# Local attention: the queries' norms move from a VectorE product into the scale of the exponentials

## The diff under test

The norms of the queries are no longer multiplied into the rotated tile; VectorE multiplies the keys alone (512 of 1024 columns). The queries' norms reach the softmax as a scale of each row: ScalarE computes exp(scale * score + bias), with the norm as the scale operand and the negated maximum times the norm as the bias. That product (128 x 8) is a new operation of the pool engine, between the maxima of both halves and the exponentials. The turn of the queries waits for the two sums of the rotation, and only the turn of the keys waits for the product. The norms are kept for three tiles instead of two. In the pool engine's program, the second half of a tile's norms moves behind the other stream's first half. Two marks of finished residual sums share a semaphore.

```diff
--- before.py
+++ after.py
@@ -247,7 +247,7 @@
         self.small = sb("small" + s, [P, 8])
         self.rstd = sb("rstd" + s, [P, TILES])
         self.ss = sb("ss" + s, [P, 2, 16])
-        self.rn = sb("rn" + s, [P, 2, 16])
+        self.rn = sb("rn" + s, [P, 3, 16])
         self.mx = sb("mx" + s, [P, 2, 4])
         self.nm = sb("nm" + s, [P, 2, 4])
         self.sums_of = sb("sums_of" + s, [P, 2, HEADS])
@@ -290,16 +290,16 @@
         self.squares = marks("squares", [(l, t, j) for l, t in LT for j in range(2)])
         self.sums = marks("sums", [(l, t, j) for l, t in LT for j in range(2)])
         self.norms = marks("norms", [(l, t, j) for l, t in LT for j in range(2)])
+        self.scaled_maxima = marks("scaled_maxima", LT)
         self.first_added = marks("first_added", LT)
         self.rotated = marks("rotated", LT)
         self.second_added = marks("second_added", LT)
         self.biased = marks("biased", ["A", ("B", 0), ("B", 1), "C", "D"])
-        self.ffn_added = marks("ffn_added", ["B"])
+        self.ffn_added = self.finished = marks("residual_added", ["B", "D"])
         self.spectra = marks("spectra", ["C qk", "C vw"])
         self.peak = marks("peak", ["C", "D"])
         self.selection_exps = marks("selection_exps", ["C", "D"])
         self.selection = marks("selection", ["C", "D"])
-        self.finished = marks("finished", ["D"])
         self.chosen = marks("chosen", ["D"])
         self.row_gates = marks("row_gates", ["D"])
         self.mask_scaled = marks("mask_scaled", ["A"])
@@ -793,7 +793,8 @@
                                     turn(st, (name, l, r), lambda n: st.t1[r % 2][:, n // 2, (2 * j + n % 2) * P:(2 * j + n % 2 + 1) * P], ring=st.U)
 
                                 if 0 <= r < TILES:
-                                    pe.wait_ge(*st.rotated.done((l, r)))
+                                    pe.wait_ge(*st.first_added.done((l, r)))
+                                    pe.wait_ge(*st.second_added.done((l, r)))
                                     turn_rotated(0, "B tq")
                                 if i < TILES:
                                     product(st, ("B qk", l, i, 1), [(tile(hT, i), wqkv[:, 512:1024])], ring=st.Q)
@@ -802,6 +803,7 @@
                                         pe.wait_ge(*st.R.emptied(("B s", l, u, e)))
                                         turn(st, ("B p", l, u, e), lambda n: st.probs[:, e, n * P:(n + 1) * P], ring=st.R)
                                 if 0 <= r < TILES:
+                                    pe.wait_ge(*st.rotated.done((l, r)))
                                     turn_rotated(1, "B tk")
                                 yield ("B turns", l, i)
                                 if 0 <= u < TILES:
@@ -1092,10 +1094,11 @@
 
                                 def exponentials(e):
                                     key = ("B s", l, u, e)
-                                    act.wait_ge(*st.maxima.done(("B", l, 2 * u + e)))
+                                    act.wait_ge(*st.scaled_maxima.done((l, u)))
                                     for n in range(4):
+                                        at = 8 * (n // 2) + 2 * (n % 2) + e
                                         last = nc.scalar.activation(st.probs[:, e, n * P:(n + 1) * P], st.R.bank(key)[:, n * P:(n + 1) * P],
-                                                                    ACT.Exp, bias=st.nm[:, e, n:n + 1])
+                                                                    ACT.Exp, bias=st.mx[:, e, n:n + 1], scale=st.rn[:, u % 3, at:at + 1])
                                     last.then_inc(st.R.empty(key), 1)
 
                                 def turned_qk(name, dst, at):
@@ -1389,15 +1392,16 @@
                                     for e in range(2):
                                         key = ("B s", l, u, e)
                                         if u:
-                                            dve.wait_ge(*st.R.emptied(("B s", l, u - 1, e)))
+                                            dve.wait_ge(*st.scaled_maxima.done((l, u - 1)))
                                         scores = made(key, st.R).rearrange("p (h k) -> p h k", h=4)
                                         v.tensor_reduce(nm[:, e, :], scores, X_AXIS, ALU.max, negate=True).then_inc(st.maxima.sem, 1)
                                 if 0 <= r < TILES:
                                     dve.wait_ge(*st.second_added.done((l, r)))
                                     dve.wait_ge(*st.first_added.done((l, r)))
                                     dve.wait_ge(*st.norms.done((l, r, 1)))
-                                    t1 = st.t1[r % 2].rearrange("p a (h d) -> p (a h) d", d=LHD)
-                                    v.tensor_tensor(t1, t1, st.rn[:, r % 2, :, None].broadcast_to([P, 2 * LHEADS, LHD]), ALU.mult
+                                    keys = st.t1[r % 2][:, :, 256:512].rearrange("p j (h d) -> p j h d", d=LHD)
+                                    of_keys = st.rn[:, r % 3, :].rearrange("p (j a h) -> p a j h", j=2, a=2)[:, 1]
+                                    v.tensor_tensor(keys, keys, of_keys[:, :, :, None].broadcast_to([P, 2, 4, LHD]), ALU.mult
                                                     ).then_inc(st.rotated.sem, 1)
                                 if i < TILES:
                                     if i >= 2:
@@ -1709,16 +1713,28 @@
                             yield ("B shift", l)
                             def norms(i, j):
                                 pool.wait_ge(*st.sums.done((l, i, j)))
-                                rn = st.rn[:, i % 2, 8 * j:8 * j + 8]
+                                if i >= 3:
+                                    pool.wait_ge(*st.R.emptied(("B s", l, i - 3, 1)))
+                                rn = st.rn[:, i % 3, 8 * j:8 * j + 8]
                                 link(g.tensor_scalar(rn, st.ss[:, i % 2, 8 * j:8 * j + 8], 1e-24, None, ALU.max))
                                 g.tensor_tensor(rn, rn, mhalf[:, 0:8], ALU.pow).then_inc(st.norms.sem, 1)
 
                             for i in range(TILES + 3):
-                                yield ("B scores", l, i)
+                                u = i - 2
+                                if 0 <= u < TILES:
+                                    if u:
+                                        pool.wait_ge(*st.R.emptied(("B s", l, u - 1, 1)))
+                                    pool.wait_ge(*st.norms.done((l, u, 1)))
+                                    pool.wait_ge(*st.maxima.done(("B", l, 2 * u + 1)))
+                                    of_queries = st.rn[:, u % 3, :].rearrange("p (j a m e) -> p a e j m", j=2, a=2, m=2)[:, 0]
+                                    g.tensor_tensor(st.mx.rearrange("p e (j m) -> p e j m", j=2), st.nm.rearrange("p e (j m) -> p e j m", j=2),
+                                                    of_queries, ALU.mult).then_inc(st.scaled_maxima.sem, 1)
                                 if i < TILES:
                                     norms(i, 0)
                                     pool.wait_ge(*st.Q.emptied(("B qk", l, i, 0)))
                                     g.tensor_tensor(st.t1[i % 2][:, 0], st.t1[i % 2][:, 0], st.t2[:, 0], ALU.add).then_inc(st.first_added.sem, 1)
+                                yield ("B scores", l, i)
+                                if i < TILES:
                                     norms(i, 1)
                                 yield ("B turns", l, i)
                                 yield ("B outputs", l, i)
```

## The computation

```python
def _layer(x, wqkv, qs, ksc, wo, lg, lb, w1, b1, w2, b2):      # twice, on 2 x 1024 tokens of 128
    h = shift_token(x)
    q, k, v = split(h @ wqkv)                  # 8 heads of 64 each
    q = l2norm(q) * qs                         # l2norm(t) = t / clip(norm(t), 1e-12)
    k = l2norm(k) * ksc
    q, k = rotary_xpos(q, k)                   # q * cos * scale + rotate_half(q) * sin * scale
    ...
    sim = einsum('bhwid,bhwjd->bhwij', bq * 8, bk)       # windows of 64 queries, 128 keys
    sim = where(mask, -finfo.max, sim)
    o = einsum('bhwij,bhwjd->bhwid', softmax(sim), bv)
    x = x + o @ wo
    ...                                        # layer norm, gated FFN

x = x + cross_attention(layernorm(x), ctx)     # stage A
x = x + ffn_with_local_attention(layernorm(x)) # stage B: two times _layer
x = x + autocorrelation(layernorm(x), ctx)     # stage C
x = x + causal_attention_and_experts(layernorm(x))  # stage D, and the experts' blocks
```

## Where the time went without the edit

| | before |
|---|---|
| time, median of 3 (lowest, highest) | 1310.75 us (1308.0, 1314.99) |
| profiled execution: its own time, its span | 1313.42 us, 1311.6 us |
| busy PE / PE weight load / DVE / ACT / POOL | 1019.3 / 640.5 / 770.9 / 525.8 / 459.1 us |
| exponentials of the local attention (L1097, ACT, 128x128) | 256, 69.9 us busy, mean 407 ns |
| powers of the norms (L1714, POOL, 128x8) | 64, 112.7 us busy, mean 1761 ns |
| one block, 234 to 323 us: busy PE / DVE / ACT / POOL | 75.64 / 65.39 / 52.64 / 44.67 us of 89 |

### Its profile

How to read it: one execution, slowest core, us unless ns; L and a number is a source line. 1 busy time by engine, 2 the same in 40 slices (tenths; PEclk the granted TensorE clock), 3 DMA queues, 4 the chain that set the end, 5 groups by cost and what they waited for, 6 DMA issues and landing times. The chain is left out here.

```text
span 1311.6 us, 22230 instructions
## 1 busy us (share of the span) xinstructions
PE 1019.3 (78%) x7903; PEld 640.5 (49%) x7903; DVE 770.9 (59%) x2308; ACT 525.8 (40%) x1482; POOL 459.1 (35%) x577
## 2 busy tenths in 40 slices
PE   4886898789787878963887897789887688961994
PEld 2553565367444423351553565457644433341894
DVE  6877963784444593165886873695344594262343
ACT  1752663465211104710762574376211103720773
POOL 6115621760321102435313831461130101425584
PEclk9998998999878697975998898999988687975998
DMA  5000100300001000016000100210000000013223
GB/s 203 2 2 17 34 10 0 97 22 6 19 0 64 1 1 1 1 71 215 9 10 12 36 13 1 81 34 10 0 19 34 31 1 0 2 67 101 58 67 115
DMA packets 26704, 48.18 MB, mean 37 GB/s; under 512 B 6605, under 2 KB 18001, under 8 KB 25184
## 3 DMA queue, kind: packets, MB, share of 16 engines
q1 hardware_dynamic: 24064, 42.48, 10.3%
q0 software_dynamic: 2528, 4.24, 1.0%
HBM read 31.72 MB, written 8.51 MB: 31 GB/s over the span
## 5 line engine op out<-in xcount | busy, mean ns | idle before, releaser
L671 PE MATMUL ps<-place,hT 128*128 128x512 f32 x224 | 127.2, 676 | 31.5 <-DVE normal L1382 29.4
L1663 POOL TENSOR_SCALAR small<-mv 128x4 f32<-128x4 f32 x32 | 7.3, 229 | 310.8 <-DVE mv L1261 310.8
L1714 POOL TENSOR_TENSOR rn<-rn,mhalf 128x8 f32<-128x8 f32 x64 | 112.7, 1761 | 5.3
L1069 ACT ACTIVATE probs<-probs,nm 128x77 f32<-128x77 f32 x256 | 88.3, 346 | 58.2 <-DVE nm L1353 58.0
L1546 DVE TENSOR_REDUCE region<-ps 128x2 f32<-128x768 f32 (+3 forms) x88 | 91.8, 1121 | 12.5 <-PE ps L948 12.5
L662 PE MATMUL ps<-cs,probs 128*77 128x128 f32 (+1 forms) x512 | 77.0, 281 | 20.2 <-ACT probs L1097 8.4
L662 PEld LDWEIGHTS ps<-cs,probs 128*77 128x77 f32 (+1 forms) x512 | 60.7, 147 | 50.3 <-issue 20.3
L1216 ACT ACTIVATE probs<-ps 128x1024 f32<-128x1024 f32 (+3 forms) x44 | 28.4, 707 | 141.9 <-PE ps L971 141.9
L1558 DVE COPY region<-ps 64x512 f32<-64x512 f32 x32 | 22.0, 689 | 97.8 <-PE ps L984 97.3
L971 PE MATMUL ps<-region 32*128 32x128 f32 (+3 forms) x512 | 75.0, 520 | 2.9 <-DVE region L1548 2.8
L1778 POOL TENSOR_SCALAR_AFFINE_SELECT probs<-probs 128x256 f32<-128x256 f32 x44 | 17.6, 407 | 164.9 <-ACT probs L1216 163.9
(11 more groups left out here) (268 smaller groups left out, 2474.0 us busy)
## 6 DMA issues: line engine op xcount, KB each, us to landing
region<-region SPq DMA_DIRECT2D x56, 130.0 KB, 2.3
place<-weights SPq DMA_DIRECT2D x4, 1668.0 KB, 10.9
region<-down_in SPq DMA_DIRECT2D x2, 2064.0 KB, 8.7
place<-constants SPq DMA_DIRECT2D x2, 2048.0 KB, 8.0
place<-up_in SPq DMA_DIRECT2D x2, 2048.0 KB, 7.9
region<-rows SPq DMA_DIRECT2D x39, 65.0 KB, 1.9
region<-routed SPq DMA_DIRECT2D x8, 256.0 KB, 4.7
wt<-weights SPq DMA_DIRECT2D x2, 640.0 KB, 6.0
```

The source lines that it names most:

```text
L671: last = nc.tensor.matmul(bank[0:rows, 0:cols], lhsT, rhs, start=(i == 0), stop=(i == len(terms) - 1))
L1069: last = nc.scalar.activation(row, row, ACT.Exp, bias=st.nm[:, i % 2, n:n + 1], accum_out=st.sums_of[:, t % 2, 4 * g + n:4 * g + n + 1])
L1714: g.tensor_tensor(rn, rn, mhalf[:, 0:8], ALU.pow).then_inc(st.norms.sem, 1)
```

## Measured

The edit cost 0.96% of the run time.

| | before | after |
|---|---|---|
| time, median | 1309.38 us (4 runs: 1305.31 to 1314.99) | 1323.85 us (4 runs: 1320.72 to 1325.94) |
| ratio after / before | | 1.0096, 95% interval 1.0064 to 1.0128 |
| span of the profiled execution | 1311.6 us | 1321.7 us |
| busy DVE / ACT / POOL | 770.9 / 525.8 / 459.1 us | 753.5 / 548.8 / 460.8 us |
| four local attention blocks, from the first squares to the first sum behind the output product | 351.23 us | 363.39 us |

A forecast was written before the change was run, and what follows sets the result against it. VectorE's program order and, in the last steps, the chain from maxima through exponentials to TensorE set the pace. Per block 5.8 us less 1.6 gives 4.2, 17 in four, taken as 14 for pool collisions: 1297 us, range 1284 to 1310.

The forecast's parts named there:

- The longer activation: ScalarE's exponentials, local attention: 458 ns with a scale operand against 407; 51 ns on all 256 would be 13 us.
- the other side: Slower case: all 256 exponentials pay (13 us), delay stays 6 us, gain stays 10 us, TensorE full: 1320 us; slower 0.11.
- The pool engine's product: Exponentials wait for both maxima and a 0.24 us pool operation: 0.8 us in fifth and sixth steps each, 1.6 per block.
- The gain in the first four steps: Local attention: shorter product with the norms and shorter waits on the path save 5.8 us per block.
- Steps 1 and 2: Second step, VectorE: two shorter products and its 1.58 us wait for the squares should give about 3 us.
- step 3: TensorE waits only 1.2 us for VectorE before a product of queries and keys; 1.4 us gain counted.
- step 4: Same TensorE wait of 1.2 us before a product of queries and keys; 1.4 us gain counted.
- The two waits that should have shrunk: VectorE's 1.58 us for the squares, second step; TensorE's 1.2 us before queries and keys, third and fourth steps.
- the 25 of the estimate: VectorE work removed: about 0.57 us off 16 products with the norms, 1.0 off the other 16, some 25 us.

## Review

### Why the prediction was wrong

The main cause of the loss is the scale operand of the exponentials: it makes each of 256 activations 92 ns longer (eight took 2.90 us instead of 2.16), and in the last two steps of a block ScalarE is on the path. With the scale operand alone added to the kernel before, it took 1329.8 us against 1311.0; with the operand alone taken out of the changed kernel it took 1306.5 us instead of 1323.9. The forecast was 1297 us (1284 to 1310), so the sign was wrong.

Point by point, with the steps of a block counted from 1 (steps 1 and 2 have no scores yet, the last is step 6 with the output product):

- **The longer activation was seen and left out of the sum: this step failed.** The prediction named it as the strongest way to the other side and priced it at 51 ns, from 458 ns for an activation with bias and scale against a mean of 407 for the exponentials, but put nothing of it into the predicted time. The mean of 407 ns hides the price: the exponentials come in rows of eight, and within the row at 297.31 us the recorded durations climb from 362 to 418 ns. In the same trace the shortest exponential took 359 ns, and activations of the same shape with a bias alone that come in rows of four had a mean of 371 (L578), so 458 ns was 87 to 99 more; the eight in a row showed 92. On the path, sixteen exponentials (eight of each stream) in each of the last two steps should cost 2 x 1.47 us per block. Measured between the changed kernels with and without the operand, with the clock at full speed in both: 1.43 us in step 5 (14.57 less 13.14) and 1.44 us in the last (16.70, with the clock held up by useless matmuls, less 15.26). That is 11.5 us in four blocks. In steps 3 and 4 of the changed kernel it costs another 0.4 us each, some 3 us in all; beside VectorE's full product it cost nothing there in three of four blocks. The Trainium skill, "ScalarE: Activation LUTs", section "What ACT_TABLE_LOAD costs", has each pointer operand of an activation add about 93 ns; this case's 92 ns agrees. The prediction's estimate for the other side, 1320 us, came near the 1323.85 measured by luck: it had the operand at half its price but all 256 on the path, 13 us against some 15 measured, too small a gain (10 us against 16), and no fall of the clock (7 us).

- **A fall of TensorE's clock was not foreseen.** Ahead of the last output matmuls TensorE waits for exponentials. After the change it was busy 4.35 of 7 us there, and its granted clock then fell from 1.00 to 0.50, 1.2 GHz: the 64 output matmuls took 4.43 us instead of 2.86. With useless matmuls in those waits (5.46 of 7 us busy) the clock stayed at 1.00, the last step shrank by 1.7 us per block, and the kernel took 1315.7 us instead of 1323.9. The Trainium skill, "TensorE: Matmul & The Clock Gate", section "What's actually happening", has the clock depend on how busy the engine has been lately, and the two traces agree. The longer waits come mostly from the scale operand: without it the fall was seen in one block of four, with the pool engine's product or without it, and in the kernel before in none.

- **The pool engine's product: right in mechanism and nearly in size.** The forecast had 1.6 us per block. Between the kernels with and without it (no scale operand in either, clock at full speed) step 5 differs by 0.95 us and the last step by 0.63, where 0.8 each were forecast: 1.58 together, 6.3 us in four blocks. The times of the two kernels differ by 8.1.

- **The gain in the first four steps: right in sign, too large, and half of it came with the clock.** The forecast had 5.8 us per block; with the keys' product alone and neither scale operand nor pool product it was 4.0, and that kernel took 1298.5 us. Steps 1 and 2 gave 2.2 us where 3 were forecast, step 3 gave 0.28 where 1.4 were forecast, and step 4 gave 1.6 against 1.4. Only 1.9 of the 4.0 us come at the same granted clock (0.9, 0.28 and 0.74 us). The rest goes with falls of TensorE's clock: the kernel before had them in steps 1 and 2 of every block and in step 4 of two blocks (20.04 us at a granted clock of 0.91 against 18.42 at 1.00), the kernel with the keys' product in two blocks and in none; no run shows whether the shorter product prevents them. So the 1.6 us of step 4 is near its forecast by luck. The two waits that should have shrunk are no shorter after the change: VectorE's for the squares 1.95 us (1.58 before), TensorE's ahead of a product of queries and keys 1.31 (1.20). Without a fall of the clock VectorE did not wait for those squares at all with its full product, and waited 0.75 us with the shorter one. What went in step 4 at the same clock is another wait, 0.63 us of TensorE for the product with the norms. In step 3 one of the two products met a sum of the pool engine and took 1.50 us instead of 0.68, more than the whole product of before (1.22). The same collisions made VectorE's busy time fall by 17 us, not the 25 of the estimate. The Trainium skill, "SBUF — State Buffer", section "SBUF: two separate sides", has a VectorE operation with two SBUF inputs and a GpSimd operation that reads SBUF exclude each other for a whole instruction; the row fits, as the product ended 0.55 us after the pool engine's sum did.

The sum as it was, in us for four blocks of the profiled runs: -16.1 from the keys' product (8.4 of it with the clock in steps 1, 2 and 4), +6.3 from the pool product, +11.5 and about +3 from the scale operand, +6.8 from the clock in the last step (1.70 x 4), together +11.5; measured +12.2.

### What to carry to other kernels

Moving a multiplication into an activation's scale is not free: an operand in SBUF lengthens every activation, here by 92 ns on 128 columns, so many short activations can pay more than a few wide VectorE products save (256 x 92 ns = 23.6 us added against 17.9 us that VectorE's product lost, 46.5 us busy before and 28.6 after). Take the price from a row with the same operands and from instructions that stand in a row, and put it into the sum wherever that engine alone is on the path, above all in the drain of a software pipeline, where nothing hides it. Ask there also how long TensorE will sit idle: the wait is paid a second time if its clock falls. And before a stage is called faster, compare blocks with the same granted clock: here it moved one step by 1.6 us with the work unchanged.

### What the runs showed that was not expected

- An added wait of about 2 us in the last step cost another 1.7 us by the granted clock (0.50 and 0.77 in the two stretches that follow), and two otherwise useless bf16 matmuls ahead of each wait for exponentials in that step gave 8.2 us of the kernel's time back.
- A VectorE product of half the columns can take longer than the whole one: 1.50 us for 512 columns beside a sum of the pool engine, 1.22 us for 1024 columns alone.
- The same scale operand, added to the kernel before, cost nothing in steps 3 and 4 of three blocks (17.62 us in step 3, and 18.41 or 20.09 in step 4, as without it); in the fourth, step 3 took 18.02 us.
- With the same program and the same waits of TensorE, step 4 of the kernel before took 18.42 us in two blocks and 20.04 and 20.11 in the others, at a granted clock of 1.00 and of 0.91 to 0.92.
